# Attention block on eight cores: in the last quarter-group TensorE takes steps two at a time

**Profiler page.** The page is one execution under the profiler, slowest core; times in us unless marked ns, Lnnn a source line. Parts: engine busy times, 40 slices in busy tenths (PEclk is TensorE's granted clock), DMA queues, the critical chain, the costliest instruction groups (busy, mean ns, idle before and its releaser), DMA issues.

```text
span 632.0 us, 18806 instructions; the slowest of 8 cores (626.6 to 632.0 us)
## 1 busy us (share of the span) xinstructions
PE 586.3 (93%) x6656; PEld 333.2 (53%) x6656; DVE 367.3 (58%) x798; ACT 530.3 (84%) x602; POOL 29.9 (5%) x50
## 2 busy tenths in 40 slices
PE   1879999999999999999999999989998999899984
PEld 0346555666555556665547655545555545555541
DVE  0435455655688888223574275756468544778666
ACT  0325799999999999999977779999999999899964
POOL 5000100000010000000100000011001000010100
PEclk9989999999999999999999999999999999999998
DMA  7999901101331111002300000034002330234507
GB/s 121 174 231 318 248 12 36 24 29 36 68 85 36 34 36 18 2 3 35 51 2 2 2 2 3 2 69 101 36 35 69 54 82 34 60 85 96 133 37 200
DMA packets 12617, 42.67 MB, mean 68 GB/s; under 512 B 1776, under 2 KB 1904, under 8 KB 11632
## 3 DMA queue, kind: packets, MB, share of 16 engines
q0 software_dynamic: 6480, 27.27, 21.7%
q1 hardware_dynamic: 6048, 14.20, 6.6%
HBM read 43.56 MB, written 8.39 MB: 82 GB/s over the span
## 4 chain that ended last, share of the span: by engine, by line
PE 75%; DVE 6%; ACT 6%; DMA 6%; issue 5%; POOL 1%; DVEq 0%; ACTq 0%; POOLq 0%; SPq 0%
PE ps_sc L540 20%; PE ps_j L494 18%; PE ps_pv L569 17%; PE ps_j L504 9%; PE ps_j L523 7%; ACT PT L621 5%; DMA wq<-wqg 3%; DMA tab_s<-tab 2%; PE ps_sc L552 2%; DVE on_s L749 1%; PE ps_j L514 1%; DMA xr<-bfrep 1%; DVE bn L786 1%; DVE bn L787 1%; ACT yqT L602 1%
## 5 line engine op out<-in xcount | busy, mean ns | idle before, releaser
L621 ACT ACTIVATE PT<-ps_sc 128x1024 bf16<-128x1024 f32 x512 | 500.4, 1024 | 54.3 <-PE ps_sc L540 40.7
L569 PEld LDWEIGHTS ps_pv<-va,PT 128*128 128x128 bf16 x4096 | 186.9, 97 | 76.6 <-issue 10.6
L569 PE MATMUL ps_pv<-va,PT 128*128 128x65 bf16 x4096 | 203.6, 193 | 3.9 <-DVE on_s L749 3.3
L540 PE MATMUL ps_sc<-qT,kT 64*128 64x512 bf16 x896 | 174.5, 386 | 6.9 <-ACT PT L621 3.1
L494 PE MATMUL ps_j<-xT,wk 128*128 128x512 bf16 x256 | 78.5, 398 | 15.9 <-DMA xT<-xTc 14.9
L494 PE MATMUL ps_j<-xT,wq 128*128 128x512 bf16 x256 | 81.5, 392 | 0.3 <-DMA wq<-wqg 0.3
L504 PE MATMUL ps_j<-wv,xT 128*128 128x256 bf16 x512 | 74.8, 275 | 0.5 <-DMA wv<-wvg 0.5
L523 PE MATMUL ps_j<-wfq,yqT 128*128 128x512 bf16 x240 | 72.1, 383 | 2.3 <-DVE raw L679 1.2
L540 PEld LDWEIGHTS ps_sc<-qT,kT 64*128 64x128 bf16 x896 | 43.7, 92 | 38.9 <-issue 17.2
L691 DVE TENSOR_TENSOR va<-ps_j,bv_s 128x512 bf16<-128x512 f32 x32 | 22.1, 693 | 60.2 <-PE ps_j L504 42.4
L504 PEld LDWEIGHTS ps_j<-wv,xT 128*128 128x128 bf16 x512 | 41.3, 98 | 28.8 <-issue 25.2
(11 more groups left out here) (66 smaller groups left out, 315.8 us busy)
## 6 DMA issues: line engine op xcount, KB each, us to landing
xr<-x POOLq DMA_DIRECT2D x4, 2048.0 KB, 55.8
xr<-bfrep POOLq DMA_DIRECT2D x16, 512.0 KB, 5.7
out<-zf SPq DMA_DIRECT2D x15, 512.0 KB, 3.1
wst<-wfh SPq DMA_DIRECT2D x16, 256.0 KB, 2.8
xT<-xTc POOLq DMA_DIRECT2D x3, 1024.0 KB, 31.7
wk<-wkg POOLq DMA_DIRECT2D x8, 256.0 KB, 5.4
wq<-wqg POOLq DMA_DIRECT2D x8, 256.0 KB, 9.5
wv<-wvg POOLq DMA_DIRECT2D x4, 512.0 KB, 8.6
```

What stands on the lines that cost most here:

```text
L540: i = e.matmul(ps_sc[:, n % 2, half * 512:(half + 1) * 512], kT[r0:r0 + 64, g % 2, hp, kt * 128:(kt + 1) * 128], qT[r0:r0 + 64, q_block(2 ...
L569: i = e.matmul(ps_pv[:, half, t * 65:t * 65 + 65], PT[:, n % 4, half * 512 + t * 128:half * 512 + (t + 1) * 128], va[:, g % 2, kt, h * 65: ...
L621: e.activation(PT[:, n % 4, :], ps_sc[:, n % 2, :], AF.Exp, bias=SHIFT, scale=0.125).then_inc(exp_done, 1)
```

**Timings so far.**

| what | before |
|---|---|
| time, median of 3 runs | 633.08 us (632.3 to 633.09) |
| the profiled execution: its own time | 633.54 us |
| the profiled execution: span of the slowest core (core 3) | 632.0 us |
| spans of the 8 cores | 626.6 to 632.0 us |
| TensorE matmul busy | 586.3 us, 93% |
| ScalarE busy | 530.3 us, 84% |
| VectorE busy | 367.3 us, 58% |
| chain that ended last, share of TensorE | 75% |
| first and last scores of steps 448 to 511 start | 533.7 and 606.5 us |

**Task.**

```python
xq, xk, xv = x @ wq.T + bq, x @ wk.T + bk, x @ wv.T + bv     # heads: 16 x 64
q, k = rope(xq), rope(xk)
attn = softmax(q @ k.T / sqrt(64)) @ xv
y = layernorm(x + attn)
out = layernorm(y + (quantize_e4m3(y) @ quantize_e4m3(w).T + bias))
```

**Change tried.** For steps 448 to 511 TensorE's order becomes: the scores of n and n + 1, then the jobs of n and n + 1, then the `pv` that belonged to both steps. All other steps, the other engines' orders, the waits, the buffers and the amount of work stay as they were.

```diff
+STEPS = [(_n,) for _n in range(-1, 448)] + [(_n, _n + 1) for _n in range(448, NSTEP, 2)]
+STEPS += [(_n,) for _n in range(NSTEP, NEND)]
...
-            for n in range(-1, NEND):
-                if 0 <= n < NSTEP:
-                    scores(n)
-                for j, lo, hi in FILL.get(n, ()):
-                    job_part(j, lo, hi)
-                for m in PV_AT.get(n, ()):
-                    pv(m)
+            for steps in STEPS:
+                for n in steps:
+                    if 0 <= n < NSTEP:
+                        scores(n)
+                for n in steps:
+                    for j, lo, hi in FILL.get(n, ()):
+                        job_part(j, lo, hi)
+                for n in steps:
+                    for m in PV_AT.get(n, ()):
+                        pv(m)
```

**After the run.** Slower: a run takes 0.87% more time than it did.

The kernel became slower: 639.12 us (median of 3 runs, 638.06 to 639.49) against 633.08 us, a ratio of 1.0087 with a 95% interval of 1.0066 to 1.0109. The profiled execution's slowest core spans 637.6 us, the others 633.4 to 637.3 us.

The account below looks back on a forecast made before the run. The prediction took steps 448 to 511 to be bound by TensorE slightly ahead of ScalarE. Savings of 2 and 0.3 us less a 1 us charge gave 1.3 us less, 631.8 us, range 629.3 to 635.0.

Parts of the forecast that it names:

- Two limits close together: Steps 448 to 511: TensorE leads slightly, ScalarE follows closely, so TensorE's savings are worth no more than a few us.
- A saving of 0.1 us in a pair of steps on TensorE, 2 us in all: Steps 448 to 511: switch from 64-row scores to full-height work paid once per pair; 3.2 us at most, 2 counted.
- 1 us for the tie to ScalarE: Steps 448 to 511: charge for second scores needing exponential n - 1 at once, ScalarE's copies and earlier bank requests.
- The 0.68 us: Product jobs in steps 448 to 511: said to wait 0.68 us for a bank already, and to ask 0.34 us earlier.
- 0.3 us won at the end: End of the steps: last exponential starts earlier and last P*V no longer waits for it, 0.3 us more saved.
- The strongest case for the other side, about 637 us: Steps 448 to 511: tie costs 0.1 us per pair, 0.5 per copy, 6.2 against 2.3 saved; slower had chance 0.28.

**Why the prediction was wrong.**

The prediction was 631.8 us, 1.3 us less than before, in a range of 629.3 to 635.0; the change made it 639.12, 6.0 us more. The change acts on the last 64 attention steps, 448 to 511, four blocks of 16. In each of them TensorE computes scores, ScalarE turns them into exponentials, and TensorE multiplies those with V two steps later (P*V); in between TensorE does a part of another job. Two buffers hold the scores.

The main cause: with two scores side by side the second one needs the exponential of the step right before the pair at the moment the first is through, and everything else that TensorE has to do for two steps stands behind it. Each delay of ScalarE then stops TensorE, and TensorE's late scores stop ScalarE. The scores' wait for exponentials went from 2.4 us in 4 places to 10.4 us in 19, and the exponentials' idle time from 3.6 to 10.3 us. The same change with only the second scores moved back behind the first step's jobs took 633.98 us; with the scores side by side and all else in the old order it took 638.49 us. From the first scores of step 448 to those of step 510 it was 71.4 us before, 77.7 with the change, 72.7 with the second scores moved back and 75.8 with the scores side by side alone: 4.4 of the 6.3 us come with the tie alone.

How tight the tie is shows when ScalarE gets less to do. With the exponentials of these steps cut to half their columns the kernel before gained 1.3 us (633.08 to 631.75 us), the changed kernel 5.3 us (639.12 to 633.83).

- **Two limits close together: right.** Of the 71.41 us from step 448 to step 510 TensorE was busy 67.50 and ScalarE 65.33, over nine tenths each. The conclusion, that a saving is worth a few us until ScalarE sets the pace, left out what it takes to keep two such engines busy: work that each can do while the other is late.
- **A saving of 0.1 us in a pair of steps on TensorE, 2 us in all: the mechanism was right, and it was half of the saving.** The prediction counted the change from the scores to the job, once in a pair instead of twice. The change back to the scores is saved once too: a pair with four product matmuls that waits for nothing takes 2.00 us where two single steps took 2.21 us. TensorE was busy 2.2 us less for the same matmuls, but the time could rarely be had: of the 31 intervals from pair to pair 5 were shorter by 0.2 us or more, 1.23 us in all.
- **1 us for the tie to ScalarE: this step failed.** The prediction named the tie, charged 1 us for it, and took it to bite at the six copies that ScalarE makes there and at the jobs that wait for their memory banks. It bit in 19 of the 32 pairs, and the scores side by side alone cost 4.4 us. With all that the change moved, the intervals that were not shorter by 0.2 us lost 7.6 us (6.35 net and 1.23 saved). The banks were a small term: TensorE's waits for VectorE and for ScalarE's copies grew from 0.8 to 1.7 us. The 0.68 us that the prediction read as a job's wait for a bank were the idle time of its weight load; the product itself waited 0.43 us for VectorE. With the copies given to VectorE one of three pairs got 0.5 us back, and a new wait of 2.17 us for VectorE and a lower clock cost more than that.
- **Not seen at all: the P*V that a block holds back.** The exponential of a block's step 5 waits for the P*V of its step 1, which the block does in its step 4; the change put it behind two scores and two steps' jobs. ScalarE waited 3.3 us for it in the four blocks, and the pairs around it lost 3.8 us. With that P*V done one step earlier the changed kernel took 636.33 us, and the 77.7 us became 75.1. By itself it costs less: with the second scores moved back ScalarE still waited 2.2 us for it, and steps 448 to 510 took 1.3 us longer than before. The rest comes from the tie, which hands its delay on.
- **0.3 us won at the end: it was lost instead.** From the first scores of the last pair to the first product behind the last P*V it was 3.49 us before (605.16 to 608.65) and 3.80 us after, in the timeline of the kernel after:

```profile
610.39 0.39 PE L556 MATMUL ps_sc<-qT,kT 64*128 64x256 bf16 x4
611.52 0.39 PE L556 MATMUL ps_sc<-qT,kT 64*128 64x256 bf16 x4 [0.74 <-ACT PT L628]
...
614.19 1.02 PE L527 MATMUL ps_j<-wfq,yqT 128*128 128x512 bf16 x4
```

  The last exponential doesn't start early, because its scores wait 0.74 us.
- **The strongest case for the other side, about 637 us, had the direction and two thirds of the loss, in part by luck.** It put the loss at the tie, but its parts were not the measured ones: 0.1 us in every pair and 0.5 us at each copy, where the loss lay in waits of up to 1.3 us, half of it in the pairs around the held-back P*V.

What stays open: the 2.1 us that the change still costs with ScalarE's load cut. On the two cores whose TensorE clock stayed up, steps 448 to 510 took 0.9 us longer than without the change (71.4 against 70.5 us), on the other six 2.3 us. In the 0.9 us the saving of TensorE stands against waits for VectorE, for a copy and for the layer norm's small operations on ScalarE; they were not taken apart. A third buffer for scores, which should loosen the tie itself, was not tried.

**What to carry to other kernels.**

Before you group work of an engine to save its switches, look at what each group's first instructions wait for: two waits on the same partner in a row leave no work between them to hide its delay. Where two engines are both over nine tenths busy, the order that alternates a wait with independent work can be worth more than the switch it costs; here 1.2 us were saved in 5 pairs and 7.6 us lost in the others. And follow each buffer's release through the new order, also in the few steps where the schedule is irregular.

**What the runs showed of the hardware.**

- A weight load of full height behind scores of 64 rows was not done ahead. Before, the job's first load came 0.32 us after the scores' start, with 0.21 us of idle before it, while P*V's loads, behind a job of full height, began 0.2 us ahead of their matmuls (549.91 for 550.13). Two scores side by side pay that once, and half of the 0.21 us a pair comes from it: 0.54 us from the first of the two to the job (542.36 to 542.90) against twice 0.32. The other half is the way back to the scores, once instead of twice: with the P*V side by side but a job between the two scores, the same pair took 2.21 us as before; with the scores side by side and each P*V behind its own job it took 2.00. The Trainium skill's page "TensorE: Matmul & The Clock Gate", section "The mechanism" of its part on packing, says that a load is pulled ahead of running matmuls when its row groups don't conflict or when it goes to the background buffer; the idle 0.21 us fits the first condition, and no run here shows the second for this switch of height.
- After the same short stops TensorE's clock fell on some cores and not on others. With the changed kernel and the halved exponentials TensorE waited 1.25 us for VectorE and shortly after 0.38 us, and on five of eight cores its clock then fell to 1.2 GHz for a while (on a sixth it fell later); those six cores needed 1.4 us more for the same steps (72.8 against 71.4 us). On core 0:

```profile
553.09 0.38 PE L518 MATMUL ps_j<-eye,yq 128*128 128x128 fp8e4 x4 [1.25 <-DVE yqT L707]
...
553.85 0.60 PE L573 MATMUL ps_pv<-va,PT 128*128 128x65 bf16 x8 [0.38 <-DVE on_s L766]
```

```profile
553.80:557.20 3.40, 3.35 (x23) 1.65 (x24) 3.29 (x6) 0.60 (x1) 0.00 (x0) 0.51 0.95 154
```

  Cores 1 and 4, which kept 2.4 GHz (granted clock 1.00 in these steps), had the same two waits, so the stop is not the whole of it. With the change and the full exponentials the clock stayed up in these steps on all cores, and before it fell in them on three (72.8 us there against 71.4 us): the loss doesn't come from the clock.
